# A different split of product tiles over TensorE, VectorE and GpSimd in a three-layer interaction kernel

## The chip, the cores and the metric

One core of a Trainium2 chip. The metric is the device time in microseconds of one execution. Lower is better.

## The reference

1024 samples, each with 39 embeddings of 16 numbers, gathered from 39 tables. Three layers, each a sum over all pairs (h, k) of products of the first input with the running one:

```python
x0 = xk = e                                   # [1024, 39, 16]
for idx, (W, b) in enumerate(((w0, b0), (w1, b1), (w2, b2))):
    z = relu(einsum('bhd,bkd,hks->bsd', x0, xk, W) + b)      # 128 rows s
    if idx != 2:
        xk = z[:, :64]; direct.append(z[:, 64:])
    else:
        direct.append(z)
logit = sum(concatenate(direct, axis=1), axis=-1)            # [1024, 256]
h = relu(concatenate([logit, dense_ctx], 1) @ W_top1 + b_top1)
h = relu(h @ W_top2 + b_top2)
y = h @ W_top3
```

All is float32.

## The kernel before, in words

**Blocks and tiles.** The samples go in 16 blocks of 64, so a block has 1024 columns (sample and dimension). A layer's contraction is cut into tiles of up to 128 rows (h, k): 7 tiles for layer 0 (three shifted copies of the 39 fields each, 117 rows, the last 78), 20 each for layers 1 and 2, so 47 tiles a block. For each tile VectorE multiplies a tile of shifted rows of x0 (in SBUF, loaded by DMA) by xk (in PSUM), at L710, and TensorE multiplies the 128x1024 product with that tile's weights into the layer's accumulator in PSUM (L812).

**Kinds.** `KINDS` (L61) has one letter per tile:
- F: the product stays float32; TensorE does a float32 matmul with `wfull`, recorded as two instructions for each half of 512 columns, four a tile.
- G: ScalarE rounds the product to `hi` in a faster type (L575), GpSimd computes `lo` = product - `hi` (L454), and TensorE does three matmuls a half, hi x whi, hi x wlo and lo x whi, six a tile.
- D: as G, but VectorE does the subtraction (L723), two products later (`DELAY = 2`), and the product is not in an SBUF slot: `held` (L293) puts it into PSUM, into xk[1] in layer 1 and into layer 0's accumulator in layer 2. In the last block's layer 2 both are taken, and D's product lies in SBUF.
- H: tile 12 of layers 1 and 2, a twin tile whose lower 64 rows hold the rounded and whose upper rows the rest (L720); four matmuls.

**Slots.** Tile j of a block has product slot j % PRODS (`product_slot`, L131), and `lo` overwrites the product in the same slot. VectorE waits for TensorE's `tile_used` before it writes a slot again. `hi` has PARTS = 4 slots, counted over the split tiles (G, D, H) of the block from 0 (`part_slot`, L140); ScalarE waits for TensorE to be done with the one before.

**Order.** A block's step is layer 1 of block n (tiles j = 0 to 19), layer 0 of block n+1 (j = 20 to 26), layer 2 of block n (j = 27 to 46). Ahead of the loop stands layer 0 of block 0; in the last block there is no layer 0, and the top layers (L854 to L890) are put between and behind. Layer 2 needs layer 1's result: ScalarE evacuates it (L541) into xk[1] in two parts, then the direct half; layer 0's seven tiles cover that time on TensorE. Before the evacuation of layer 1 ScalarE rounds layer 0's tiles 0 to 2 (`XK1_AFTER = 3`), then evacuates xk, then rounds tile 3 (`DIRECT1_AFTER = 4`), then evacuates direct, then the rest. TensorE issues a split tile's hi part first and its lo part behind the next tile's first part (`late` in `contract`, L803).

**GpSimd's order** is written out by hand: in each layer it goes through the G tiles (`layer`, L486), one subtraction each, and behind each come some of the 20 gathers (L444) for the block three ahead: `GATHERS` gives 4 to layer 0, 8 to layer 2 and 8 to layer 1, spread over the layer's G tiles (in layer 1 over all but the last two). No gathers from step 13 on. In the last block it also splits the top layers' weights (`split_top`, L469), the first half's logits (`split_logits`, L475) and top1 (`split_top1`, L483), each behind the tile given in `after`. SyncE's queue loads the x0 tiles, each after a count of products.

**Weights.** `wfull` has one 128x128 piece per F tile; `whi` and `wlo` one per split tile. They are loaded and split before the first tile.

```python
between = max(1, len(tiles) - (2 if l == 1 else 0))
for i, t in enumerate(tiles):
    subtract(n, at + t)
    if t in after:
        after[t]()
    if m is not None and i < between:
        gather(parity, start + i * (stop - start) // between,
               start + (i + 1) * (stop - start) // between)
```

Of the kernel before, what the change touches and what calls it, by code (L numbers as in the profile page):

```python
# [57 lines left out]
TILES1, TILES2 = TOP1 // 128, TOP2 // 128  # L58
HALVES = BATCH // BANK

KINDS = ["GFFGFFF", "GFDGF" * 2 + "GFHGF" + "GFDGF", "GFFGF" + "GFFGD" + "GFHGF" + "GFDGF"]  # L61
SHORT = 12
TILES = [list(range(T0)),
         list(range(T0)) + list(range(T0, T0 + 5)) + [TWIN] + list(range(T0 + 5, TWIN)),
# [1 line left out]
assert all(ts[SHORT] == TWIN for ts in TILES[1:])  # L66
assert all(k.count("H") == 1 and k[SHORT] == "H" for k in KINDS[1:])
SPLITS = [[t for t, k in enumerate(ks) if k in "GD"] + [t for t, k in enumerate(ks) if k == "H"] for ks in KINDS]
FULLS = [[t for t, k in enumerate(ks) if k == "F"] for ks in KINDS]
SPLIT_AT = [0, len(SPLITS[0]), len(SPLITS[0]) + len(SPLITS[1])]  # L70
FULL_AT = [0, len(FULLS[0]), len(FULLS[0]) + len(FULLS[1])]
N_SPLIT = sum(map(len, SPLITS))
N_FULL = sum(map(len, FULLS))
PRODS, PARTS = 6, 4


ORDER = [(1, t) for t in range(T1)] + [(0, t) for t in range(T0)] + [(2, t) for t in range(T1)]
L1, L0, L2 = 0, T1, T1 + T0
KIND = [KINDS[l][t] for l, t in ORDER]


def rows(l, t):
    if l == 0:
        return ROWS0 if t < T0 - 1 else LAST0
    return 128
# [29 lines left out]
def reached(n, j, kinds):  # L115

    of_step = sum(k in kinds for k in KIND)
    if is_step(n, PROLOGUE):
        return sum(KIND[i] in kinds for i in range(L0, j + 1))
    prologue = sum(k in kinds for k in KINDS[0])  # L120
    if j < 0:
        return n * of_step + prologue - sum(k in kinds for k in KIND[STEP + j + 1:])
    return n * of_step + prologue + sum(KIND[i] in kinds for i in executed(n) if i <= j)
# [7 lines left out]
def product_slot(j):  # L131
    return j % PRODS
# [7 lines left out]
def part_slot(j):  # L140
    return sum(k != "F" for k in KIND[:j]) % PARTS
# [11 lines left out]
def build(nc, ids, base, table, w0, w0t, w1, w2, b0, b1, b2, dense, wt1, bt1, wt2, bt2, wt3, out):  # L153
# [7 lines left out]
    with ExitStack() as ctx:  # L161
# [123 lines left out]
        def past_end(n, ahead):  # L285

            return isinstance(n, int) and n + ahead > LAST
# [137 lines left out]
        @block.gpsimd  # L425
        def _(pool):
            def take_indices(m, parity, reuse=True):

                if reuse:

                    pool.wait_ge(rows_gathered[parity], 8 * PAIRS * (m - parity))
                pool.nop(nofuse=True)
                nc.gpsimd.tensor_copy(block_idx[parity][:, :], rows_idx[:, bass.ds(m * PAIRS, PAIRS)]
                                      ).then_inc(idx_ready, 1)

                pool.wait_ge(idx_ready, m + 1)
                if reuse:

                    pool.wait_ge(rows_written, 2 * 16 * (m - 1))
                pool.nop(nofuse=True)  # L440

            def gather(parity, start, stop):
                for i in range(start, stop):
                    pool.indirect_dma_start(  # L444
                        out=emb[parity][:, i * DIM:(i + 1) * DIM], out_offset=None, in_=table,
                        in_offset=bass.IndirectOffsetOnAxis(ap=block_idx[parity][:, i:i + 1], axis=0),
                    ).then_inc(rows_gathered[parity], 16)

            def subtract(n, j):

                r = rows(*ORDER[j])

                pool.wait_ge(hi_ready, reached(n, j, "DGH"))  # L453
                nc.gpsimd.tensor_tensor(lo[0:r, product_slot(j), :], prod[0:r, product_slot(j), :],  # L454
                                        hi[0:r, part_slot(j), :].bitcast(f32), ALU.subtract).then_inc(lo_ready_g, 1)

            pool.wait_ge(ids_loaded, 32)
            nc.gpsimd.tensor_tensor(rows_idx[:, :], rows_idx[:, :], base_sb[:, :], ALU.add).then_inc(idx_added, 1)
            pool.wait_ge(idx_added, 1)
            take_indices(0, 0, reuse=False)  # L460
            gather(0, 0, PAIRS)
            take_indices(1, 1, reuse=False)
            gather(1, 0, 14)

            def split_top():

                for i, (w, w_hi, w_lo) in enumerate(((wt1_sb, wt1_hi, wt1_lo), (wt2_sb, wt2_hi, wt2_lo))):
                    pool.wait_ge(top_rounded, i + 1)
                    nc.gpsimd.tensor_tensor(w_lo, w, w_hi.bitcast(f32), ALU.subtract).then_inc(top_split, 1)  # L469

            def split_logits():

                for i, logit in enumerate((logit01, logit2)):
                    pool.wait_ge(logits_rounded, i + 1)
                    nc.gpsimd.tensor_tensor(logits_r[0][:, i, BANK:], logit[:, BLOCK:BLOCK + BANK],  # L475
                                            logits_r[0][:, i, 0:BANK].bitcast(f32), ALU.subtract
                                            ).then_inc(logits_split[0], 1)

            def split_top1(first, last):

                for m in range(first, last):
                    pool.wait_ge(top1_rounded, m + 1)
                    nc.gpsimd.tensor_tensor(top1_lo[0][:, m, :], top1[0][:, m, :], top1_hi[0][:, m, :].bitcast(f32),  # L483
                                            ALU.subtract).then_inc(top1_split[0], 1)

            def layer(n, l, m=None, parity=0, gathers=(0, 0)):  # L486

                at, tiles = (L0, L1, L2)[l], [t for t, k in enumerate(KINDS[l]) if k == "G"]
                start, stop = gathers
                if past_end(n, 1):  # L490

                    after = {} if l == 1 else {3: split_top, 8: split_logits, 15: lambda: split_top1(0, 1),
                                               18: lambda: split_top1(1, TILES1)}
                else:
                    after = {}
                between = max(1, len(tiles) - (2 if l == 1 else 0))
# [10 lines that stand above are left out]
            GATHERS = {0: (0, 4), 2: (4, 12), 1: (12, PAIRS)}  # L507
            layer(PROLOGUE, 0, 1, 1, (14, PAIRS))
            take_indices(2, 0)
            gather(0, 0, 8)  # L510
            layer(0, 1, 2, 0, (8, PAIRS))

            def step(n, parity):

                m = None if past_end(n, 3) else n + 3
                if m is not None:
                    take_indices(m, 1 - parity)
                if not past_end(n, 1):
                    layer(n, 0, m, 1 - parity, GATHERS[0])
                layer(n, 2, m, 1 - parity, GATHERS[2])  # L520
                if not past_end(n, 1):
                    layer(n + 1, 1, m, 1 - parity, GATHERS[1])

            with pool.Fori(0, (BLOCKS - 3) // 2) as g:
                step(2 * g, 0)
                step(2 * g + 1, 1)
            for n in range((BLOCKS - 3) // 2 * 2, BLOCKS):
                step(n, n % 2)
# [449 lines left out]
```

## Time and profile before

| what | value |
|---|---|
| median of 3 runs | 1272.51 us (1272.19 to 1273.25) |
| the profiled execution's own time | 1273.18 us |
| its span | 1271.4 us |
| mean granted TensorE clock | 0.995 |
| TensorE, weight loads | 94%, 57% busy |
| VectorE, ScalarE, GpSimd | 83%, 45%, 80% busy |

Busy times and names come from one profiled execution, whose time lies 0.7 us above the median. PE is TensorE, DVE VectorE, ACT ScalarE, POOL GpSimd. Matmuls are pipelined, so records overlap; distances between starts tell their cost. `lo<-prod,hi` is the subtraction, `hi<-prod` (or `hi<-xk`, `hi<-acc`) the rounding, `prod<-x_tiles,xk` the product.

### The profile page before, as it was taken

What the parts mean: (1) busy time and instruction counts of PE and PEld (TensorE: products, weight loads), DVE (VectorE), ACT (ScalarE), POOL (GpSimd) and SP (SyncE); (2) the same over time, 40 slices, a digit from 0 to 9 for tenths busy, and PEclk for the clock granted to TensorE, in tenths of its full rate; (3) what the DMA queues carried; (4) which work ended last, traced back from release to release, by engine and by line L of the source; (5) the groups of instructions that cost most, each with busy time, mean ns of one, the idle gap of its engine ahead of it and who ended that gap; (6) DMA issues with size and microseconds to landing.
All of it is one profiled execution on the core that took longest, in us unless ns stands there. A gap on an engine that the chain in (4) does not pass through costs nothing.

```text
span 1271.4 us, 14871 instructions
## 1 busy us (share of the span) xinstructions
PE 1192.3 (94%) x3864; PEld 727.2 (57%) x3864; DVE 1050.0 (83%) x915; ACT 577.9 (45%) x560; POOL 1014.6 (80%) x637
## 2 busy tenths in 40 slices
PE   0379999999999999999999999999999999999899
PEld 0145666656565665656565665656566565656555
DVE  2267988989898898989888898989889898989761
ACT  1035444454544444444544445454544445454443
POOL 6788888888888888888888898888888885656571
PEclk9989999999999999999999999999999999999899
DMA  5782908264371907355281916347290825434000
GB/s 122 253 266 64 329 9 310 65 227 143 112 262 44 331 8 259 111 179 196 67 308 23 308 51 239 131 136 239 44 331 7 291 83 194 173 126 126 1 1 1
DMA packets 110141, 196.01 MB, mean 154 GB/s; under 512 B 52911, under 2 KB 64270, under 8 KB 110121
## 3 DMA queue, kind: packets, MB, share of 16 engines
q1 hardware_dynamic: 99881, 193.13, 44.8%
q0 software_dynamic: 10240, 2.64, 2.3%
q8 instruction: 9, 0.15, 0.0%
q14 instruction: 11, 0.09, 0.0%
HBM read 193.17 MB, written 12.78 MB: 162 GB/s over the span
## 4 chain that ended last, share of the span: by engine, by line
POOL 53%; PE 21%; issue 20%; DMA 5%; SPq 1%; ACT 0%; POOLq 0%; DVE 0%
POOL lo L454 31%; POOL emb L444 22%; PE acc L812 18%; DMA x_rows<-emb 3%; DMA emb<-table,block_idx 2%; SPq L341 0%; PE xk L863 0%; PE acc L863 0%; PE acc L890 0%; PE xk L866 0%; PE acc L866 0%; DMA base_sb<-base 0%; ACT hi L575 0%; PE xk L879 0%; POOLq L453 0%
## 5 line engine op out<-in xcount | busy, mean ns | idle before, releaser
L710 DVE TENSOR_TENSOR prod<-x_tiles,xk 128x1024 f32<-128x1024 f32 (+2 forms) x643 | 756.4, 1214 | 156.1 <-PE acc L812 108.8
L454 POOL TENSOR_TENSOR lo<-prod,hi 128x1024 fp32r<-128x1024 f32 (+1 forms) x288 | 687.7, 2391 | 159.1 <-ACT hi L575 149.4
L812 PE MATMUL acc<-prod,wfull 128*128 128x512 f32 (+2 forms) x1408 | 662.6, 595 | 0.0
L575 ACT ACTIVATE hi<-prod 128x1024 fp32r<-128x1024 f32 (+1 forms) x291 | 308.0, 1059 | 401.4 <-DVE prod L710 320.3
L812 PE MATMUL acc<-hi,whi 128*128 128x512 f32 (+1 forms) x800 | 353.3, 442 | 61.7 <-issue 57.0
L812 PEld LDWEIGHTS acc<-prod,wfull 128*128 128x128 f32 (+2 forms) x1408 | 267.3, 190 | 207.0 <-issue 178.4
L444 POOL DMA_INDIRECT emb<-table,block_idx x320 | 309.4, 967 | 66.5 <-issue 55.6
L812 PE MATMUL acc<-lo,whi 128*128 128x512 f32 (+1 forms) x736 | 313.5, 514 | 15.0 <-POOL lo L454 14.9
L812 PE MATMUL acc<-hi,wlo 128*128 128x512 f32 (+1 forms) x800 | 316.2, 395 | 0.0
L812 PEld LDWEIGHTS acc<-lo,whi 128*128 128x128 f32 (+1 forms) x736 | 138.0, 190 | 148.3 <-issue 95.8
L812 PEld LDWEIGHTS acc<-hi,whi 128*128 128x128 f32 (+1 forms) x800 | 151.1, 189 | 116.8 <-issue 82.2
L812 PEld LDWEIGHTS acc<-hi,wlo 128*128 128x128 f32 (+1 forms) x800 | 151.1, 189 | 53.2 <-issue 21.8
L541 ACT ACTIVATE xk<-acc,bias 64x1024 f32<-64x1024 f32 x64 | 69.0, 1078 | 59.8 <-PE acc L812 59.0
L575 ACT ACTIVATE hi<-xk 128x1024 fp32r<-128x1024 f32 x64 | 65.5, 1024 | 63.0 <-DVE xk L710 61.6
L575 ACT ACTIVATE hi<-acc 128x1024 fp32r<-128x1024 f32 x45 | 46.3, 1029 | 91.9 <-DVE acc L710 91.9
L710 DVE TENSOR_TENSOR xk<-x_tiles,xk 128x1024 f32<-128x1024 f32 x64 | 78.4, 1224 | 0.0
L710 DVE TENSOR_TENSOR acc<-x_tiles,xk 128x1024 f32<-128x1024 f32 x45 | 55.2, 1227 | 22.0 <-PE acc L812 16.2
L723 DVE TENSOR_TENSOR lo<-xk,hi 128x1024 fp32r<-128x1024 f32 x48 | 58.4, 1217 | 0.0
L541 ACT ACTIVATE direct<-acc,bias 64x1024 f32<-64x1024 f32 (+1 forms) x48 | 53.1, 1107 | 6.7 <-PE acc L812 5.9
L768 DVE TENSOR_REDUCE logit<-direct 128x1024 f32 (+1 forms) x33 | 39.9, 1210 | 4.7 <-ACT direct L541 4.7
L723 DVE TENSOR_TENSOR lo<-acc,hi 128x1024 fp32r<-128x1024 f32 x30 | 36.5, 1217 | 0.0
L538 ACT ACTIVATE xk<-x_stack 117x1024 f32<-117x1024 f32 x16 | 16.4, 1028 | 30.7 <-DMA x_stack<-x_rows 26.8
(66 smaller groups left out, 170.9 us busy)
## 6 DMA issues: line engine op xcount, KB each, us to landing
x_tiles<-x_rows SPq DMA_DIRECT2D x304, 512.0 KB, 9.3
x_rows<-x_rows SPq DMA_DIRECT2D x16, 624.0 KB
x_tiles<-x_rows SPq DMA_DIRECT2D x32, 256.0 KB
x_stack<-x_rows SPq DMA_DIRECT2D x48, 156.0 KB
emb<-table,block_idx POOLq DMA_INDIRECT x320
x_rows<-emb SPq DMA_DIRECT2D x16, 152.0 KB
x_tiles<-w SPq DMA_DIRECT2D x1, 768.0 KB
x_tiles<-w SPq DMA_DIRECT2D x1, 704.0 KB
```

Of the source, the lines that this page charges most:

```text
L444: pool.indirect_dma_start(out=emb[parity][:, i * DIM:(i + 1) * DIM], out_offset=None, in_=table, in_offset=bass.IndirectOffsetOnAxis(ap=bl ...
L454: nc.gpsimd.tensor_tensor(lo[0:r, product_slot(j), :], prod[0:r, product_slot(j), :], hi[0:r, part_slot(j), :].bitcast(f32), ALU.subtract) ...
L538: nc.scalar.activation(xk[0][0:ROWS0, :], x0_stack[0:ROWS0, :], ACT.Copy).then_inc(stack_copied, 1)
L541: return nc.scalar.activation(dst, src, ACT.Relu, bias=bias[first:last, l:l + 1])
L575: nc.scalar.activation(hi[0:r, part_slot(j), :], held(n, parity, j)[0:r, :], ACT.Copy).then_inc(hi_ready, 1)
L710: nc.vector.tensor_tensor(held(n, parity, j)[0:r, :], in0, in1, ALU.mult).then_inc(product_ready, 1)
L723: nc.vector.tensor_tensor(lo[0:r, product_slot(j), :], held(n, parity, j)[0:r, :], hi[0:r, part_slot(j), :].bitcast(f32), ALU.subtract).th ...
L768: return nc.vector.tensor_reduce(dst[:, bass.ds(column, BLOCK)], src[:, :].rearrange("p (s d) -> p s d", d=DIM), AX.X, ALU.add)
L812: mm = nc.tensor.matmul(z[:, c], w[0:r], part[0:r, c], start=first and i == 0, stop=last and i == len(weights) - 1)
```

## The change

Three more tiles a block are split, and eight instead of five of the split ones are subtracted by VectorE out of PSUM; the number of GpSimd's tiles stays 18, and as before no two of them are neighbours in the order of the tiles. The product slots go from six to eight. In the last block, the top layers' splits on GpSimd are hung onto other tiles, since the old ones are no G any more.

| layer | before: F, G, D, H | after: F, G, D, H |
|---|---|---|
| 0 | 5, 2, 0, 0 | 4, 3, 0, 0 |
| 1 | 8, 8, 3, 1 | 7, 7, 5, 1 |
| 2 | 9, 8, 2, 1 | 8, 8, 3, 1 |
| block | 22, 18, 5, 2 | 19, 18, 8, 2 |

```diff
-KINDS = ["GFFGFFF", "GFDGF" * 2 + "GFHGF" + "GFDGF", "GFFGF" + "GFFGD" + "GFHGF" + "GFDGF"]
+KINDS = ["GFGFGFF", "GFDGFDGFDGFGHGFDGFDF", "GFGFGFGFGDGFHGFDGFDF"]
...
-PRODS, PARTS = 6, 4
+PRODS, PARTS = 8, 4
...
-                    after = {} if l == 1 else {3: split_top, 8: split_logits, 15: lambda: split_top1(0, 1),
-                                               18: lambda: split_top1(1, TILES1)}
+                    after = {} if l == 1 else {4: split_top, 8: split_logits, 13: lambda: split_top1(0, 1),
+                                               16: lambda: split_top1(1, TILES1)}
```

## Rows read from the trace of the kernel before

**Rows 1.** The page's busy times, share of the span and instructions.

```profile
PE 1192.3 (94%) x3864; PEld 727.2 (57%) x3864; DVE 1050.0 (83%) x915; ACT 577.9 (45%) x560; POOL 1014.6 (80%) x637
```

**Rows 2.** The page's chain that ended last, by engine and by line.

```profile
POOL 53%; PE 21%; issue 20%; DMA 5%; SPq 1%; ACT 0%; POOLq 0%; DVE 0%
POOL lo L454 31%; POOL emb L444 22%; PE acc L812 18%; DMA x_rows<-emb 3%; DMA emb<-table,block_idx 2%; SPq L341 0%; PE xk L863 0%; PE acc L863 0%; PE acc L890 0%; PE xk L866 0%; PE acc L866 0%; DMA base_sb<-base 0%; ACT hi L575 0%; PE xk L879 0%; POOLq L453 0%
```

**Rows 3.** Windows from evacuation to evacuation: length, busy (instructions), clock, DMA, GB/s.

```profile
core 0: us, PE busy (x) PEld busy (x) DVE busy (x) ACT busy (x) POOL busy (x), PEclk, DMA share, GB/s
400.95:473.38 72.43, 71.71 (x235) 43.99 (x234) 64.63 (x57) 34.71 (x33) 62.45 (x39) 1.00 0.49 165
...
1052.90:1124.37 71.47, 71.47 (x235) 44.08 (x234) 63.60 (x56) 34.81 (x34) 42.21 (x18) 1.00 0.46 163
```

**Rows 4.** Timeline of TensorE, end of layer 1: start, us, operation, idle before.

```profile
468.15 0.73 PE L812 MATMUL acc<-lo,whi 128*128 128x512 f32 x2 [0.72 <-POOL lo L454]
```

**Rows 5.** Timeline of GpSimd, layers 0 to 2, and the end of layer 1.

```profile
476.71 2.39 POOL L454 TENSOR_TENSOR lo<-prod,hi 117x1024 fp32r<-117x1024 f32 x1 [1.05 <-ACT hi L575]
...
480.52 0.94 POOL L444 DMA_INDIRECT emb<-table,block_idx  x1 [0.30 <-issue]
481.48 2.37 POOL L454 TENSOR_TENSOR lo<-prod,hi 128x1024 fp32r<-128x1024 f32 x1
...
485.00 2.37 POOL L454 TENSOR_TENSOR lo<-prod,hi 128x1024 fp32r<-128x1024 f32 x1
...
538.16 4.74 POOL L454 TENSOR_TENSOR lo<-prod,hi 128x1024 fp32r<-128x1024 f32 x2
```

**Rows 6.** Timeline of TensorE: F to F across a G, then split to split.

```profile
490.30 1.88 PE L812 MATMUL acc<-prod,wfull 128*128 128x512 f32 x4
...
493.41 1.88 PE L812 MATMUL acc<-prod,wfull 128*128 128x512 f32 x4
...
498.24 0.39 PE L812 MATMUL acc<-hi,whi 128*128 128x512 f32 x1
...
499.62 0.39 PE L812 MATMUL acc<-hi,whi 128*128 128x512 f32 x1
```

**Rows 7.** Timeline of VectorE: an H subtraction and the two products behind it.

```profile
501.78 1.23 DVE L720 TENSOR_TENSOR hi<-acc,hi 64x1024 fp32r<-64x1024 f32 x1
503.04 2.35 DVE L710 TENSOR_TENSOR prod<-x_tiles,xk 128x1024 f32<-128x1024 f32 x2
```

**Rows 8.** Waits from 466 to 540 us: us in total, times, longest.

```profile
DVE prod L710 <- PE acc L812: 6.2, 7, 1.4
...
ACT hi L575 <- PE acc L812: 4.5, 1, 4.5
```

**Rows 9.** Timeline of ScalarE, from the evacuation of layer 1 on.

```profile
473.38 2.17 ACT L541 ACTIVATE xk<-acc,bias 64x1024 f32<-64x1024 f32 x2 [2.85 <-PE acc L812]
475.58 1.06 ACT L575 ACTIVATE hi<-prod 117x1024 fp32r<-117x1024 f32 x1
476.66 1.11 ACT L541 ACTIVATE direct<-acc,bias 64x1024 f32<-64x1024 f32 x1
```

**Rows 10.** Timelines of GpSimd and ScalarE, end of the first block's layer 1.

```profile
103.62 4.70 POOL L454 TENSOR_TENSOR lo<-prod,hi 128x1024 fp32r<-128x1024 f32 x2
...
111.25 2.17 ACT L541 ACTIVATE xk<-acc,bias 64x1024 f32<-64x1024 f32 x2 [3.51 <-PE acc L812]
```

**Rows 11.** Timelines of GpSimd and TensorE, last block, around split_logits (L475).

```profile
1215.52 3.55 POOL L475 TENSOR_TENSOR pairs_r<-logit,pairs_r 128x512 fp32r<-128x512 f32 x2
...
1219.36 1.12 PE L863 MATMUL acc<-x_tiles 16*128 16x512 f32 x2
```

**Rows 12.** Instructions that touch `lo`: VectorE's, duration ns min/median/max, first and last start.

```profile
L723 DVE TENSOR_TENSOR lo<-xk,hi x48: 1215/1217/1218, 74.8 to 1189.7; 128x1024 fp32r<-128x1024 f32 x48
L723 DVE TENSOR_TENSOR lo<-acc,hi x30: 1215/1217/1218, 134.8 to 1159.6; 128x1024 fp32r<-128x1024 f32 x30
L723 DVE TENSOR_TENSOR lo<-prod,hi x2: 1424/2174/2924, 1215.2 to 1237.3; 128x1024 fp32r<-128x1024 f32 x2
```

## The prediction

> **What bounds the kernel now.** I read the busy shares first, then the chain, then windows cut at one repeating event. TensorE is busy 94% of the span, VectorE 83%, GpSimd 80% [rows 1]. The chain names GpSimd for half the span [rows 2], which is misleading: its subtractions and gathers are followed back one behind the other, whether or not anything waited. What decides is TensorE. The event to cut at is ScalarE's evacuation of layer 1's result, once a block. Such a window with gathers lasts 72.43 us, with TensorE busy 71.71; one without gathers lasts 71.47 and TensorE is busy for all of it [rows 3]. So a block is 71.47 us of matmul, and where gathers run, 0.96 more. That 0.96 stands at one place: at the end of layer 1 TensorE waits for a `lo` of GpSimd [rows 4], which works without a break there and does two `lo` side by side [rows 5]. Thirteen periods are of this kind, since gathers go into the steps n = 0 to 12 of GpSimd; two are free of it.
>
> **Terms of TensorE.** F is a full tile (4 recorded matmuls), G and D split ones (6). From F to F with a G between is 3.11 us; two split tiles in a row start 1.38 apart [rows 6]. So F costs 1.73, a split tile 1.38, and an H, with 4 of its 6 matmuls, 0.92. Check: 22 F, 23 G and D and 2 H give 38.06 + 31.74 + 1.84 = 71.6 against 71.47 measured. After the change there are 19, 26 and 2: three tiles a block at 0.35 less, 1.05 us. A block of matmul becomes 70.42. The rows put a split tile at 0.23 per matmul. The Trainium skill (TensorE: Matmul & The Clock Gate, Phases on the wall clock) gives a gap of about 216 ns between such matmuls; by it a split tile would cost 1.30, three tiles save 1.3 a block, and the end would be some 4 us earlier. I take the rows.
>
> **VectorE.** It gains three subtractions a block. Two operations end 2.35 us after the first began, one alone takes 1.21, so each costs 1.14 [rows 7], and 64.6 busy [rows 3] becomes some 68 of 71. Five or six times a block a D product now stands right behind the subtraction of the D before it, on whose semaphore it waits. No row shows this; bounds are nothing and 0.30, the gap that GpSimd leaves between two gathers [rows 5]. I take 0.1, near the H subtraction's 1.26 to the next start, 0.12 over the usual [rows 7]. Is it late for anybody? Put 0 at the evacuation of layer 1. Layer 2's tile 10 takes the slot of tile 2, free at 17.1 (below). From there to the subtraction of layer 1's D at 18 are 42 operations: 47.9, plus 0.8 for waits and 0.3 for a slot, so 66.1. TensorE wants that `lo` two operations before the next evacuation, at about 68.6. Margin 2.5 us; VectorE costs nothing.
>
> **The two slots.** They let VectorE run 8 products ahead instead of 6 and take away waits of VectorE on TensorE, 6.2 of 74 us [rows 8], nearly all slack. The rounding buffers stay four, so ScalarE waits for TensorE's fourth split tile back. Before, 25 splits a block made slot 0 follow slot 0 over the block's edge, a wait of 4.5 us [rows 8]; 28 are a multiple of four and this goes. No time for TensorE by itself, but G of layer 1 starts earlier. At the densest place, tile 10 of layer 2, rounding waits for tile 4's `lo` (20.2), and is done at 21.3, while GpSimd wants it at 26.9: hidden.
>
> **GpSimd, what is late next.** It still has 18 `lo` and 20 gathers. A `lo` with one gather takes 3.53, with two 4.77 [rows 5]. Layer 0 now has G at 0, 2, 4 and layer 2 has G at 0, 2, 4, 6, 8, 10, where TensorE needs only 3.11 per G and F. So GpSimd falls back 0.42 per G. Its start is fixed by ScalarE: the pair of evacuations 2.20, direct 1.11, rounding of layer 0's tile 4 and handover 1.15 [rows 9], so at 4.46 its `lo` begins. Before, the G at tile 3 was rounded ahead of direct. Then two gathers: layer 2's tile 0 at 9.23, tile 8 four steps of 3.53 later at 23.35, done at 25.8. TensorE ends layer 1 at -0.19, layer 0 takes 4 x 1.73 + 3 x 1.38 = 11.06, four pairs 12.44 (tile 2's slot free at 17.1), two hi parts 1.84: it wants `lo` of tile 8 at 25.2. **New stall 0.6 us.** Tile 10: done 29.3, wanted 28.8 + 0.6, level. Tile 13 of layer 1, the old place: its G at 11 and 13 have only two gathers between them, and it is done at 61.2 against 62.9 wanted, so the old 0.96 goes.
>
> **Sum.** A period with gathers: 70.42 + 0.6 = 71.02 against 72.43, 1.41 less, x 13 = 18.3. Two without: 2.1. First block: from its first `lo` to layer 1's end GpSimd works all through, with as many `lo` (10) and gathers as before, and ends at 108.3, the evacuation following at 111.25 [rows 10]. After the change it ends the same, but its last G is at 16 instead of 18, and TensorE still has that `lo`, D and F behind it, 0.46 + 1.38 + 1.73 + 0.19 = 3.8 instead of 2.9: +0.8, rounded down. Last block: split_logits now stands behind five `lo` instead of four, one more at 2.35. TensorE began the top layer 0.3 us behind split_logits [rows 11] and is otherwise ready some 1.6 earlier than the new end of it, so all of it is lost: +2.3. Here D's product lies in SBUF; an added subtraction costs 1.4 to 2.9 [rows 12], beside the top layer's matmuls, nothing on the path. SP's loads go by product counts and come 20 tiles ahead; weights load while the first gathers run: nothing. In all -18.3 - 2.1 + 0.8 + 2.3 = -17.3 on the profiled execution's 1273.2 (span 1271.4 plus 1.8 around it), 1255.9; the median of the runs is 0.7 lower, so **1255.2 us**.
>
> **Rivals.** (a) No new stall: the chain is short only 0.6 us, and a handover earlier than I add up would close it. 13 x 0.6 less: 1247.4. For it: the terms are pessimistic by 0.1 here and there. 13%. (b) GpSimd falls back further: if ScalarE enters the evacuation late because layer 0's tile 2 is rounded just before it, each microsecond is one of stall. At 1.5 instead of 0.6: 1267. Against it: tile 2's product should be ready some 2 us before. 17%. (c) VectorE becomes the bound, the other sign: it must finish the D at layer 1's tile 18 behind reduction, stack wait and product of layer 0. Point of decision: a chain 2.5 longer than my 66.1 stops TensorE, one 3.6 longer takes all the gain. At 5 longer (0.6 more for each of the eight D and H) a block lasts 73.5, that is 13 x 1.1 + 2 x 2.0 + 3.1 more: 1294. Against it: the H subtraction, which waits on a semaphore too, costs 0.12 over the usual, not 0.6 [rows 7]. 5%. (d) VectorE and GpSimd block one another: VectorE's only two subtractions from an SBUF product took 1424 to 2924 ns, the 78 from PSUM 1215 to 1218 [rows 12]. If three more a block paid even 1.7 extra, the chain is 5 longer as in (c), so about 1294; for this the PSUM operand must not protect when there are more of them, and 78 even durations speak against: 2%. By the Trainium skill (SBUF — State Buffer, SBUF: two separate sides) the pair is an exclusive lock taken by a VectorE operation with two SBUF inputs; the trace agrees, as the 2924 ns show. (e) The gains are eaten by several small waits and it ends within 0.2% (2.5 us, what a measurement of this kernel can tell): 4%, and 2% to slightly slower.
>
> **Chances.** Forecast with a stall between 0.3 and 1.1: 57%. Faster: 57 + 13 + 17 = 87%, same 4%, slower 9%. The range holds (a) and all of (b) up to a stall of 1.5: 1246.5 to 1267.
>
> **What would show it.** Period between evacuations of layer 1 near 71.0 with gathers and 70.4 without. TensorE's wait for `lo` gone at layer 1's end and found at layer 2's tile 8, about 0.6. ScalarE's 4.5 us wait at layer 1's start gone. VectorE near 68 busy a block, its subtractions still 1217 ns. Top layer starting later behind split_logits. Wrong it is if the periods are above 71.5, if TensorE waits for a `lo` of VectorE, or if the last evacuations lie as far from the end as before.

## The result, and the profile after

The changed kernel takes 1265.13 us, the median of 13 runs (1263.76 to 1272.89), against 1272.19 for the kernel before (13 runs beside it, 1270.70 to 1273.25): a ratio of 0.9952, 95% interval 0.9939 to 0.9965. It is faster, by 7 us and not by the 17 forecast. The time lies inside the range put down (1246.5 to 1267), close to the end that rival (b) gives. The runs of the new kernel lie 9 us apart, those of the old one 2.6.

The profiled execution took 1263.88 us, with a span of 1262.0. Busy times on the page, to be read beside [rows 1]:

```profile
PE 1177.7 (93%) x3960; PEld 745.0 (59%) x3960; DVE 1109.7 (88%) x963; ACT 627.1 (50%) x608; POOL 1013.9 (80%) x637
```

TensorE has 14.6 us less, VectorE 60 more, GpSimd the same. What decides is read in the windows from evacuation to evacuation of layer 1, as in [rows 3]: one with gathers, then the two without. The columns are length, busy PE, PEld, DVE, ACT and POOL with their instructions, the granted clock, DMA's share and GB/s.

```profile
399.01:470.66 71.65, 70.75 (x241) 44.99 (x241) 68.31 (x61) 37.81 (x36) 62.45 (x40) 1.00 0.51 167
1043.92:1114.48 70.56, 70.56 (x242) 45.23 (x242) 68.24 (x61) 37.80 (x36) 42.77 (x18) 1.00 0.47 165
1114.48:1184.43 69.95, 69.91 (x238) 44.40 (x236) 63.74 (x56) 34.64 (x34) 40.37 (x17) 1.00 0.35 114
```

A block with gathers fell from 72.43 to 71.65 and not to 71.02; the others fell by 1.2 in the mean. The last of them is the shorter by 0.61, 0.52 of it because the last block has no layer 0: nothing is rounded ahead of that evacuation, which follows TensorE's end of layer 1 by 0.19 us, where the one before it came 0.71 behind. In the window of 71.65 TensorE idles at one place:

```profile
424.73 0.73 PE L812 MATMUL acc<-lo,whi 128*128 128x512 f32 x2 [0.90 <-POOL lo L454]
```

This is layer 2's tile 8, the place forecast. The wait at layer 1's end [rows 4] is gone. TensorE was ready 1.07 us before 424.73: its last hi part starts at 423.43, and such a part costs 0.23 [rows 6], though its record is modelled longer, so the idle time shown is only 0.90. How GpSimd gets there is in its timeline, behind the evacuation at 399.01:

```profile
403.34 2.40 POOL L454 TENSOR_TENSOR lo<-prod,hi 117x1024 fp32r<-117x1024 f32 x1 [0.62 <-ACT hi L575]
405.88 0.97 POOL L444 DMA_INDIRECT emb<-table,block_idx  x1
407.16 0.94 POOL L444 DMA_INDIRECT emb<-table,block_idx  x1 [0.30 <-issue]
408.13 2.39 POOL L454 TENSOR_TENSOR lo<-prod,hi 128x1024 fp32r<-128x1024 f32 x1
...
422.28 2.39 POOL L454 TENSOR_TENSOR lo<-prod,hi 128x1024 fp32r<-128x1024 f32 x1
```

Tile 4 of layer 0 begins at +4.33 (forecast 4.46), layer 2's tile 0 at +9.12 (9.23), its tile 8 at +23.27 (23.35). That chain came out as added up. What did not is where its zero lies against TensorE. ScalarE's timeline:

```profile
397.92 1.06 ACT L575 ACTIVATE hi<-prod 117x1024 fp32r<-117x1024 f32 x1 [2.33 <-DVE prod L710]
399.01 2.17 ACT L541 ACTIVATE xk<-acc,bias 64x1024 f32<-64x1024 f32 x2
401.20 1.11 ACT L541 ACTIVATE direct<-acc,bias 64x1024 f32<-64x1024 f32 x1
402.21 1.04 ACT L575 ACTIVATE hi<-prod 117x1024 fp32r<-117x1024 f32 x1
```

In [rows 9] the evacuation was preceded by a wait for TensorE. Here it follows the rounding of layer 0's tile 2 without a gap, and that rounding had waited 2.33 us for VectorE. TensorE's last full tile of layer 1 starts at 396.65, and its four matmuls cost 1.73 (the record is again modelled longer), so TensorE had ended layer 1 at 398.38, 0.63 us before the evacuation and not 0.19:

```profile
396.65 1.88 PE L812 MATMUL acc<-prod,wfull 128*128 128x512 f32 x4
```

So the whole GpSimd chain starts 0.45 late. The changed kernel's own first period shows what this costs: its evacuation, at 112.38, follows TensorE's end by only 0.18, and TensorE's idle time at tile 8 is 0.46 there, where it is 0.89 to 0.94 in the twelve periods behind:

```profile
138.11 0.73 PE L812 MATMUL acc<-lo,whi 128*128 128x512 f32 x2 [0.46 <-POOL lo L454]
```

VectorE is late because its chain from layer 2's tile 10 (start 415.81, +16.8) to the subtraction of layer 1's tile 18 ended at +68.3 and not at +66.1:

```profile
415.81 2.35 DVE L710 TENSOR_TENSOR prod<-x_tiles,xk 128x1024 f32<-128x1024 f32 x2 [0.74 <-PE acc L812]
418.08 1.22 DVE L723 TENSOR_TENSOR lo<-acc,hi 128x1024 fp32r<-128x1024 f32 x1
419.42 1.23 DVE L710 TENSOR_TENSOR acc<-x_tiles,xk 128x1024 f32<-128x1024 f32 x1
...
437.56 2.35 DVE L710 TENSOR_TENSOR prod<-x_tiles,xk 128x1024 f32<-128x1024 f32 x2 [0.93 <-PE acc L812]
...
466.07 1.22 DVE L723 TENSOR_TENSOR lo<-xk,hi 128x1024 fp32r<-128x1024 f32 x1
```

From a subtraction to the product that waits for it are 1.34 us, 0.20 over the usual 1.14, where the forecast took 0.1; it happens seven times. And at layer 1's tile 3 VectorE waits 0.93 for a slot (that of layer 2's tile 16), which TensorE frees late because of the new stall. That wait is not what makes the evacuation late: in e2 below there is neither the stall nor the wait, and the evacuation still comes 0.63 behind TensorE's end. The other small waits of VectorE in this stretch are 0.24 and 0.15 for TensorE and 0.17 for ScalarE.

### The profile page after: what moved, and what is told of

Same layout as the page of the kernel before. It is cut to its first block, busy times and chain, and to the rows that moved or that the text cites. A ratio compares the mean times of both kernels' runs of the same rounds, so it can differ in the third digit from the quotient of the medians.

```text
span 1262.0 us, 15377 instructions
## 1 busy us (share of the span) xinstructions
PE 1177.7 (93%) x3960; PEld 745.0 (59%) x3960; DVE 1109.7 (88%) x963; ACT 627.1 (50%) x608; POOL 1013.9 (80%) x637
## 4 chain that ended last, share of the span: by engine, by line
POOL 51%; PE 22%; issue 18%; DMA 6%; DVE 1%; ACT 1%; SPq 1%; POOLq 0%; DVEq 0%; ACTq 0%
POOL lo L454 31%; PE acc L812 19%; POOL emb L444 19%; DMA x_rows<-emb 3%; DMA emb<-table,block_idx 2%; DVE prod L710 1%; SPq L341 0%; DMA x_tiles<-x_rows 0%; ACT hi L575 0%; POOL pairs_r L469 0%; DMA x_rows<-x_rows 0%; PE acc L863 0%; PE xk L863 0%; PE acc L890 0%; POOL pairs_r L475 0%
## 5 line engine op out<-in xcount | busy, mean ns | idle before, releaser
L710 DVE TENSOR_TENSOR prod<-x_tiles,xk 128x1024 f32<-128x1024 f32 (+2 forms) x596 | 697.7, 1213 | 83.9 <-PE acc L812 36.0
L812 PE MATMUL acc<-prod,wfull 128*128 128x512 f32 (+2 forms) x1216 | 574.1, 594 | 0.0
L812 PE MATMUL acc<-hi,whi 128*128 128x512 f32 (+1 forms) x896 | 373.3, 417 | 59.7 <-ACT hi L575 59.7
L812 PE MATMUL acc<-lo,whi 128*128 128x512 f32 (+1 forms) x832 | 357.0, 510 | 21.0 <-POOL lo L454 21.0
L812 PE MATMUL acc<-hi,wlo 128*128 128x512 f32 (+1 forms) x896 | 354.6, 396 | 0.0
L812 PEld LDWEIGHTS acc<-prod,wfull 128*128 128x128 f32 (+2 forms) x1216 | 230.7, 190 | 172.8 <-issue 147.5
L812 PEld LDWEIGHTS acc<-lo,whi 128*128 128x128 f32 (+1 forms) x832 | 155.3, 190 | 165.4 <-issue 96.2
L812 PEld LDWEIGHTS acc<-hi,whi 128*128 128x128 f32 (+1 forms) x896 | 169.6, 189 | 109.8 <-issue 63.4
L812 PEld LDWEIGHTS acc<-hi,wlo 128*128 128x128 f32 (+1 forms) x896 | 169.5, 189 | 48.8 <-issue 10.8
L575 ACT ACTIVATE hi<-xk 128x1024 fp32r<-128x1024 f32 x96 | 98.6, 1027 | 137.0 <-DVE xk L710 129.5
L710 DVE TENSOR_TENSOR xk<-x_tiles,xk 128x1024 f32<-128x1024 f32 x96 | 117.8, 1227 | 8.1 <-issue 0.5
L723 DVE TENSOR_TENSOR lo<-xk,hi 128x1024 fp32r<-128x1024 f32 x80 | 97.4, 1217 | 0.0
```

The lines of the kernel that those rows point to most:

```text
L575: nc.scalar.activation(hi[0:r, part_slot(j), :], held(n, parity, j)[0:r, :], ACT.Copy).then_inc(hi_ready, 1)
L710: nc.vector.tensor_tensor(held(n, parity, j)[0:r, :], in0, in1, ALU.mult).then_inc(product_ready, 1)
L723: nc.vector.tensor_tensor(lo[0:r, product_slot(j), :], held(n, parity, j)[0:r, :], hi[0:r, part_slot(j), :].bitcast(f32), ALU.subtract).th ...
L812: mm = nc.tensor.matmul(z[:, c], w[0:r], part[0:r, c], start=first and i == 0, stop=last and i == len(weights) - 1)
```

## The experiments

Two theories after the result. **A**: a block is 70.5 us of matmul plus the stall at layer 2's tile 8, and that stall is GpSimd's chain from layer 0's tile 4, its zero shifted by ScalarE's late entry. **B**: VectorE, 68.3 us busy of 71.65, sets the block, so help for GpSimd gives nothing. All edits are to the changed kernel unless said otherwise. "Period" is a window with gathers. e4, e5, e6, e7 and e11 have one run each, e1, e2, e3, e8 and e10 four, e12 five.

| kernel | edit | period | time, us |
|---|---|---|---|
| before | | 72.43 | 1272.2 |
| changed | | 71.65 | 1265.1 |
| e1 | tile 4 rounded before direct | 71.07 | 1260.2 |
| e2 | one gather from layer 0 to layer 1 | 70.50 | 1255.7 |
| e3 | six slots | 73.93 | 1301.1 |
| e4 | kernel before with eight slots | 72.43 | 1272.8 |
| e5 | reduction moved | 71.21 | 1260.4 |
| e6 | tile 2 rounded behind the evacuation | 73.66 | 1294.3 |
| e7 | last block's splits earlier | 71.67 | 1269.4 |
| e8 | e1 + e2 + e7 | 70.47 | 1254.1 |
| e10 | top layer later | 71.65 | 1266.4 |
| e11 | first block's gathers spread | 71.66 | 1263.0 |
| e12 | e2 + e10 + e11 | 70.50 | 1248.7 |

**e1, tile 4 before direct.**

```diff
-            XK1_AFTER, DIRECT1_AFTER = 3, 4
+            XK1_AFTER, DIRECT1_AFTER = 3, 5
```

> Edit: ScalarE rounds layer 0's tile 4 before it evacuates the direct half, not behind it. Theory A (the block is 70.5 us of matmul plus a stall at layer 2's tile 8, fed by GpSimd's chain from layer 0's tile 4): GpSimd's subtraction of tile 4 starts 0.6 earlier (3.7 instead of 4.33 behind the evacuation), TensorE's wait for lo falls from 1.07 to about 0.45, the period from 71.65 to about 71.0, the time by 8 to about 1257. Theory B (VectorE's chain of 68.3 us now sets the block): period stays 71.6, and a wait for VectorE's lo appears.

Ratio to the kernel before 0.9916 (0.9891 to 0.9941). GpSimd's tile 4 starts 3.73 behind the evacuation, right behind its gather, and TensorE's wait shrinks:

```profile
402.81 2.40 POOL L454 TENSOR_TENSOR lo<-prod,hi 117x1024 fp32r<-117x1024 f32 x1
```
```profile
424.22 0.73 PE L812 MATMUL acc<-lo,whi 128*128 128x512 f32 x2 [0.32 <-POOL lo L454]
```

0.6 earlier at tile 4 is 0.58 off the period. A holds, B falls. The time fell by 5 us only, not by the 8 expected: in the profiled execution TensorE's first matmul starts 2.6 us later than in the changed kernel's (52.85 against 50.29), and from the last evacuation to the end it takes 79.1 us instead of 77.6.

**e2, a gather moved.**

```diff
-            GATHERS = {0: (0, 4), 2: (4, 12), 1: (12, PAIRS)}
+            GATHERS = {0: (0, 3), 2: (3, 11), 1: (11, PAIRS)}
```

> Edit: layer 0 gets 3 gathers instead of 4, layer 1 gets 9 instead of 8, so that only one gather lies between layer 0's tile 4 and layer 2's tile 0. Theory A: all of GpSimd's lo in layer 2 come 1.25 earlier, the wait of 1.07 goes, period 70.5 to 70.7, time 12 to 14 lower, about 1252. Theory B: the period stops at 71.2 or above with waits for VectorE or ScalarE in place of GpSimd's.

Ratio 0.9859 (0.9834 to 0.9884), 1251.7 to 1258.6 in four runs. TensorE is busy for all of the period:

```profile
396.42:466.92 70.50, 70.50 (x241) 45.17 (x241) 68.25 (x61) 37.81 (x36) 62.44 (x40) 1.00 0.51 169
```

So 70.50 is the matmul of a block, 0.08 from the 70.42 forecast, and the changed kernel's stall costs 1.15. VectorE at 68.25 of 70.50 still does not bound it. The evacuation at 396.42 comes 0.63 behind TensorE's end of layer 1, as late as in the changed kernel, and here that costs nothing. The time is 9.5 us lower and not the 12 to 14 expected; the last section has the rest.

**e3, six slots,** and **e4, the slots alone** (the same line the other way round, in the kernel before).

```diff
-PRODS, PARTS = 8, 4
+PRODS, PARTS = 6, 4
```

> Edit: the new kinds with six product slots, as before. The prediction on record says that the two slots are nearly all slack: then 1265. Theory B': with 8 subtractions on VectorE the slots carry the change: layer 2's tile 10 waits for tile 4 instead of tile 2, 3.1 us later, the chain to layer 1's tile 18 ends some 2 later than TensorE wants it, the period goes to 73 or 74 with TensorE waiting for VectorE's lo, time 1285 to 1300, slower than the kernel before.

> Edit: the kernel before with eight product slots instead of six and its old kinds. Theory: its 0.96 us wait at the end of layer 1 is GpSimd's, and GpSimd's start is bound by the rounding slots, which do not change: period stays 72.4, time 1272 within 2. If the slots by themselves set GpSimd's start, the wait shrinks and the period falls towards 71.5, time 1260.

e3 is slower than the kernel before, ratio 1.0221 (1.0193 to 1.0249). So the slots carry the change: the kinds alone cost 1.5 us a block, the slots alone give nothing (72.43, as before), together they give 0.78. The period was forecast (73 to 74), and the time lies 1 us above its range; the engine that TensorE waits for was not as expected. In e3's period from 411.09 to 485.03 these are TensorE's waits, the first in layer 2, two in layer 1. Their idle time adds up to 2.3 of the 3.4 us by which the period is longer than e2's; as above, the records show less than the whole wait:

```profile
436.82 0.73 PE L812 MATMUL acc<-lo,whi 128*128 128x512 f32 x2 [0.98 <-POOL lo L454]
471.05 0.73 PE L812 MATMUL acc<-lo,whi 128*128 128x512 f32 x2 [0.81 <-POOL lo L454]
475.82 0.73 PE L812 MATMUL acc<-lo,whi 128*128 128x512 f32 x2 [0.49 <-POOL lo L454]
```

They are for GpSimd. The reason stands one step back, on GpSimd and VectorE:

```profile
450.99 2.38 POOL L454 TENSOR_TENSOR lo<-prod,hi 128x1024 fp32r<-128x1024 f32 x1 [2.45 <-ACT hi L575]
```
```profile
450.81 1.22 DVE L710 TENSOR_TENSOR xk<-x_tiles,xk 128x1024 f32<-128x1024 f32 x1
```

Layer 1's tile 2 is multiplied 39.7 us behind the evacuation, in the changed kernel 36.4 (435.41). So GpSimd, with nothing to do for 2.45 us at layer 1's start, enters it late and never catches up. In this period no matmul of TensorE waits for a `lo` of VectorE.

**e5, the reduction moved.**

```diff
                         if t == 0:
-                            if not is_step(n, PROLOGUE):
-                                sum_direct2(n)
+                            if not is_step(n, PROLOGUE) and KIND[j - DELAY] in "DH":
+                                subtract(n, parity, j - DELAY)
...
                     product(n, parity, j)
+                    if l == 2 and t == 8 and not past_end(n, 1):
+                        sum_direct2(n)
-                    if j - DELAY >= start and KIND[j - DELAY] in "DH":
+                    if j - DELAY >= start and KIND[j - DELAY] in "DH" and j != L0:
```

> Edit: VectorE's reduction of direct2 is moved out of the start of layer 0 to layer 2's tile 8, and the subtraction of layer 1's tile 18 takes its place ahead of layer 0's tile 0. Theory A: layer 0's tile 2 comes 1.1 earlier, ScalarE enters the evacuation 0.45 earlier behind TensorE's end of layer 1 (0.2 instead of 0.64), the wait at tile 8 falls by about 0.4, period about 71.25, time 5 lower. If the late entry costs nothing: period 71.65.

The period falls by 0.44, the late entry and no more. ScalarE is done with tile 2 early and waits for TensorE again; TensorE's wait at tile 8 falls from 0.90 to 0.48 (the edit adds a line, so L812 is L813 here):

```profile
397.29 1.06 ACT L575 ACTIVATE hi<-prod 117x1024 fp32r<-117x1024 f32 x1 [1.20 <-DVE prod L710]
399.07 2.17 ACT L541 ACTIVATE xk<-acc,bias 64x1024 f32<-64x1024 f32 x2 [0.72 <-PE acc L813]
```
```profile
424.82 0.73 PE L813 MATMUL acc<-lo,whi 128*128 128x512 f32 x2 [0.48 <-POOL lo L454]
```

**e6, the rounding behind the evacuation,** which also brings the evacuation forward, but makes GpSimd wait.

```diff
-            XK1_AFTER, DIRECT1_AFTER = 3, 4
+            XK1_AFTER, DIRECT1_AFTER = 2, 4
```

> Edit: ScalarE rounds layer 0's tile 2 behind the evacuation of layer 1 instead of ahead of it. Theory A (what counts is when GpSimd can begin tile 4 and layer 2): the evacuation is 0.45 earlier, but tile 2's lo starts 3.5 behind TensorE's end of layer 1 and tile 4's at 7.0 instead of 5.0, so the wait at tile 8 grows by about 2, period 73.7, time about 1292. Rival (the late evacuation is itself the whole cost): period 71.2, time 1259.

Period 73.66, one run 1294.3: 2.0 us a block slower. GpSimd's tile 2 starts 3.3 us behind the evacuation at 408.38:

```profile
411.72 2.40 POOL L454 TENSOR_TENSOR lo<-prod,hi 117x1024 fp32r<-117x1024 f32 x1 [2.69 <-ACT hi L575]
```

With e5 this fixes what matters: not when the evacuation starts, but when GpSimd can have tile 4 behind it.

**e7 and e10, the last block.**

```diff
e7:
-                    after = {} if l == 1 else {4: split_top, 8: split_logits, 13: lambda: split_top1(0, 1),
+                    after = {} if l == 1 else {2: split_top, 6: split_logits, 13: lambda: split_top1(0, 1),
e10:
-                    after = {} if l == 1 else {4: split_top, 8: split_logits, 13: lambda: split_top1(0, 1),
+                    after = {} if l == 1 else {4: split_top, 10: split_logits, 13: lambda: split_top1(0, 1),
...
-            TOP_AFTER, TOP1_AFTER = (2, 7), 13
+            TOP_AFTER, TOP1_AFTER = (2, 7), 14
...
-                contract(n, L2, STEP, accumulator(2, parity), (L2 + 10, lambda: top_layer1(0)) if past_end(n, 1) else None)
+                contract(n, L2, STEP, accumulator(2, parity), (L2 + 13, lambda: top_layer1(0)) if past_end(n, 1) else None)
```

> Edit: in the last block split_top comes behind tile 2 and split_logits behind tile 6 instead of 4 and 8, so that two and four subtractions stand before them as in the kernel before. Theory: the two waits of the last block, 1.27 for lo and 1.37 for split_logits, go, and from the last evacuation of layer 1 to the end it is 75.3 instead of 77.6; the periods stay 71.65.

> Edit: in the last block split_logits comes behind tile 10 instead of 8, TensorE's first top layer behind tile 13 instead of 10, and ScalarE's first top relu behind the rounding of tile 13. Theory C (the run-to-run spread of the changed kernel, 1263.8 to 1272.9 against 1270.7 to 1273.3 before, comes from a lower granted clock that follows TensorE's two new waits in the last block, 1.27 and 1.37 us): the wait of 1.37 goes, the profiled last stretch falls from 77.6 to about 76.3, and long runs become rarer. If the spread is as wide as before the edit, the clock does not depend on that wait. Periods stay 71.65.

e7's expectation missed. Of e10's, the wait of 1.37 went as expected, but the last stretch did not get shorter. In the changed kernel TensorE waits twice in the last block behind the first tile:

```profile
1204.12 0.72 PE L812 MATMUL acc<-lo,whi 128*128 128x512 f32 x2 [1.27 <-POOL lo L454]
1209.96 1.12 PE L863 MATMUL acc<-x_tiles 16*128 16x512 f32 x2 [1.37 <-POOL pairs_r L475]
```

In e7 the splits come early and the `lo` behind them late; TensorE waits 3.5 us in all instead of 2.6:

```profile
1202.26 0.72 PE L812 MATMUL acc<-lo,whi 128*128 128x512 f32 x2 [1.07 <-POOL lo L454]
1210.43 0.73 PE L812 MATMUL acc<-lo,whi 128*128 128x512 f32 x2 [2.48 <-POOL lo L454]
```

In e10 a wait for VectorE's H subtraction takes the place of the one for split_logits. In the last block that subtraction reads two SBUF operands and takes 2.28 us, where it took 1.23 in the block before:

```profile
1215.32 0.50 PE L812 MATMUL acc<-hi,whi 128*128 128x512 f32 x1 [1.16 <-DVE hi L720]
```

So neither shortens the last stretch (82.2 and 78.2 us against 77.6). In e7 the two waits are 0.9 us of the 4.7; there the granted clock was also 0.80 and 0.86 in the two stretches of 10 us from 1205.37 on, where the changed kernel's was 1.00 from 1200 on. e10's four runs, 1265.9 to 1268.8, are closer together than the changed kernel's 13.

**e8, e1 and e2 together with e7.**

> Edit: tile 4 rounded before direct, 3 gathers in layer 0 and 9 in layer 1, and the last block's splits behind tiles 2 and 6. Theory A: the chain from tile 4 has more room than it needs, so next to the moved gathers the earlier rounding gives nothing more, period 70.5 to 70.7; the last block gives 2, time about 1251. If VectorE's chain is now the bound, the period equals the one with the moved gathers alone and TensorE waits for VectorE.

Period 70.47, ratio 0.9876 (0.9846 to 0.9905). Next to the moved gather the early rounding gives 0.03. No wait for VectorE appeared. The 2 us expected of e7's part did not come: the last stretch takes 79.1 us, with waits of 0.58 and 2.46 for `lo`, against 77.6 in the changed kernel.

**e11, the first block's gathers spread.**

```diff
-                between = max(1, len(tiles) - (2 if l == 1 else 0))
+                between = max(1, len(tiles) - (2 if l == 1 and not (isinstance(m, int) and m == 2) else 0))
```

> Edit: in the first block's layer 1 the 12 gathers are spread over all seven subtractions instead of the first five. Theory: TensorE's end of that layer hangs on the lo of tile 13, behind all 12 gathers; with four gathers fewer in front of it that lo comes up to 5 us earlier, and from TensorE's first matmul to the first evacuation of layer 1 it is about 59 instead of 62.1 us. If tile 16's lo were what counts (as the prediction had it), nothing is gained, since gathers then stand in front of it too.

From TensorE's first matmul (50.73) to the first evacuation (108.24) it is 57.5 us instead of 62.1 (50.29 to 112.38). The next period is 73.33 instead of 71.65, so 2.9 stays. In the changed kernel the last two `lo` of that layer and TensorE behind them are

```profile
101.62 4.71 POOL L454 TENSOR_TENSOR lo<-prod,hi 128x1024 fp32r<-128x1024 f32 x2
```
```profile
104.03 0.72 PE L812 MATMUL acc<-lo,whi 128*128 128x512 f32 x2 [1.71 <-POOL lo L454]
```

and from 104.03 TensorE works through to the evacuation: it is tile 13's `lo` that counts, the first of the two, with 8.3 us of matmul behind it.

**e12, the version that beats both.** e2, e10 and e11 together.

> Edit: one gather moved from layer 0 to layer 1, the first block's gathers spread over all seven, and the top layer's splits later. If the three are independent: periods of 70.5, first evacuation 3 us earlier than in the changed kernel, last stretch near 76.3, in all 1247 to 1250, the fastest of all.

1248.65 us, five runs from 1247.8 to 1250.4, ratio to the kernel before 0.9817 (0.9804 to 0.983). The first evacuation comes 4.6 us earlier than in the changed kernel (107.81 against 112.38, expected 3). The last stretch takes 79.7 us and not 76.3, so e10's part shows no gain in this execution. Its period is 70.50 with TensorE busy throughout:

```profile
391.44:461.94 70.50, 70.50 (x241) 45.18 (x241) 68.26 (x61) 37.81 (x37) 62.41 (x40) 1.00 0.51 169
```

## Why the prediction was wrong in size, step by step

The comparison is between profiled executions, 1263.9 against 1255.9 forecast: 8.0 us short.

- **Matmul terms: right.** 70.42 forecast, 70.50 in e2 and e12. By the estimate from the Trainium skill's gap (TensorE: Matmul & The Clock Gate, Phases on the wall clock), 1.30 a split tile, the block would be near 70.2; the trace does not agree.
- **Old stall gone, new one at layer 2's tile 8, fed by GpSimd from layer 0's tile 4: right**, and shown by e1, e2 and e6.
- **Size of the stall: the step that failed.** "New stall 0.6 us", measured 1.15 (71.65 less e2's 70.50). With 0.08 more matmul that is 0.63 a period, 13 times, 8.2 us: as much as the whole miss. 0.44 of it is ScalarE's late entry, shown by e5 and by the first period above; with it TensorE's wait comes to 1.07, and the 0.08 between that and 1.15 was not traced. The prediction named this mechanism as rival (b), with 17%, and spoke against it that tile 2's product should be ready some 2 us early. It was not: VectorE's chain ended at 68.3 and not at 66.1, and its end came 2.7 us before TensorE's end of layer 1 where the terms give 4.7. "VectorE costs nothing" was the sentence at fault. It asked only whether TensorE waits for VectorE's `lo`, not who else waits for the product behind it.
- **The price of a product that waits for the subtraction before it:** 0.1 taken, 0.20 measured, seven times. "No row shows this" held for the rows picked, not for the trace of the kernel before: layer 2's tile 12 waits there for the subtraction of tile 9 directly ahead of it, and starts 1.33 us behind it, 0.19 over the usual 1.14. In [rows 7], from which 0.1 was taken, the product behind the H subtraction does not wait for it.

```profile
496.93 1.22 DVE L723 TENSOR_TENSOR lo<-acc,hi 128x1024 fp32r<-128x1024 f32 x1
498.26 1.23 DVE L710 TENSOR_TENSOR acc<-x_tiles,xk 128x1024 f32<-128x1024 f32 x1
```

- **"The two slots ... nearly all slack": wrong.** The waits they take away were slack in the kernel before (e4: nothing gained), not in the new one (e3: 2.3 us a block lost). The sum for VectorE had used them without saying so, by starting its chain at tile 2's slot.
- **Rounding buffers:** ScalarE's 4.5 us wait at layer 1's start went, as said.
- **First block:** +0.8 forecast; from the first matmul it was +3.2 (62.1 against 52.34 to 111.25, 58.9). The step took tile 16's `lo` as the last to count; tile 13's was. In this execution TensorE began 2.0 us earlier, so only 1.1 of it shows in the sum. That is luck: in the other traces with the new kinds TensorE's first matmul starts anywhere from 50.3 to 52.9 us.
- **Last block:** +2.3 forecast, +2.0 measured (77.57 against 75.56), but of two waits, 1.27 and 1.37, of which only the second was named. That the size fits is luck too: e1 and e6, with the same last block, took 79.1 there, e2 85.4.
- **The rest of the sum:** the two periods without gathers gave 2.4 us instead of 2.1; with the first and the last block, 0.3 off each, the small misses nearly cancel.
- **Rival (a)**, no stall: not so, 1.15. **Rival (c)**, VectorE the bound: fell with e2. **Rival (d)**, port contention: VectorE's subtractions from PSUM took 1215 to 1225 ns again, 125 of them; only the three from SBUF products took 1404 to 2656. By the Trainium skill (SBUF — State Buffer, SBUF: two separate sides), a VectorE operation with two SBUF inputs and a GpSimd operation that reads SBUF take one shared pair of ports in turn. The trace agrees:

```profile
L723 DVE TENSOR_TENSOR lo<-xk,hi x80: 1215/1217/1224, 72.6 to 1178.8; 128x1024 fp32r<-128x1024 f32 x80
L723 DVE TENSOR_TENSOR lo<-acc,hi x45: 1215/1218/1225, 131.9 to 1147.0; 128x1024 fp32r<-128x1024 f32 x45
L723 DVE TENSOR_TENSOR lo<-prod,hi x3: 1404/2094/2656, 1204.9 to 1226.1; 128x1024 fp32r<-128x1024 f32 x3
```

## What to carry to other kernels

When a sum leaves one engine as the next bound by half a microsecond, look up what fixes the start of its chain and follow that start back too: here it was a rounding that waited for a product of an engine counted as free. A buffer whose waits are slack today can carry a change that loads the engine behind it; try the change with and without it before calling it free. And before work is moved between engines, spread what is movable on the late engine: one gather moved (e2) gave 1.15 us a block on top of the change, the change itself 0.78. Whether a moved gather would also have removed the old stall in the kernel before was not tried.

## What was not expected of the hardware

The spread of the runs grew from 2.6 to 9.1 us. The traces show two parts of it. One is TensorE's first matmul, which starts between 50.3 and 52.9 us in the thirteen profiled executions. The larger one is TensorE's granted clock in the last block. The changed kernel, e1, e2, e5 and e6 have the same last block, and from the last evacuation to the end they took 77.6, 79.1, 85.4, 77.6 and 79.1 us. In e2's execution the granted clock was 0.50 of full in one stretch of 10 us (full is 2.4 GHz, 0.50 is 1.2) and 0.75 in the next, where the changed kernel's has 1.00. In both, TensorE had waited 1.37 for split_logits just before, in e2 until 1196.93:

```profile
1201.00:1211.00 10.00, 10.00 (x18) 4.65 (x16) 4.04 (x4) 3.55 (x5) 3.60 (x2) 0.50 0.00 0
1211.00:1221.00 10.00, 10.00 (x26) 5.87 (x26) 2.47 (x3) 3.31 (x5) 2.16 (x1) 0.75 0.00 1
```

The longest of the changed kernel's runs, 1272.9, has a mean clock of 0.985, the others 0.988 to 0.995. That the new waits bring this about is not shown. For it speaks that e10 and e12, which lack the wait for split_logits, spread over 2.9 and 2.6 us, in four and five runs. Against the wait for split_logits as the cause speaks e8, which has no such wait but one of 2.46 for a `lo`, and whose four runs spread over 9.7 us; and e12's last block too has a stretch at 0.83.
